# A lag of two steps between statistics and normalised rows in a pipelined normalise, aggregate and project stage

## The diff under test

The statistics of step j are now normalised in step j + 2, not j + 1; every later part of the stage has one step more of lag. The steps that are put among the last of the graph attention are moved by one to match, and the loop by itself begins at step 7. `ln_stats`, `rstd` and `nbias` have four buffers, and the waits that protect them look four back, in all four layer norms. No arithmetic is changed.

```diff
@@ -28,6 +28,7 @@
 EPS = 1e-5
 NEG = -1e30
 SLOPE = 0.2
+LN_RING = 4
 
 
 VECS = [("bih", 16), ("bg0", 1), ("b1", 2), ("g1", 2), ("be1", 2), ("b2", 1), ("g2", 1), ("be2", 1), ("a", 2)]
@@ -118,9 +119,9 @@
         bg1_all = sb("bg1_all", [P, P])
         deg = sb("deg", [P, CH])
         dinv = sb("dinv", [P, CH])
-        stats = sb("ln_stats", [P, 2, CH, 6])
-        rstd = sb("ln_rstd", [P, 2, CH])
-        nbias = sb("ln_bias", [P, 2, CH])
+        stats = sb("ln_stats", [P, LN_RING, CH, 6])
+        rstd = sb("ln_rstd", [P, LN_RING, CH])
+        nbias = sb("ln_bias", [P, LN_RING, CH])
         neg_half, d_eps = sb("neg_half", [P, CH]), sb("d_eps", [P, CH])
         quarter_d, sqrt_d = sb("quarter_d", [P, CH]), sb("sqrt_d", [P, CH])
         ln_d, ln_s, ln_q, ln_dd = (sb(f"ln_{k}", [P, CH]) for k in ("diff", "sum", "vars", "diff2"))
@@ -244,10 +245,10 @@
 
         def ln_stats(dve, st, lag, nth):
 
-            b, r = st.b(lag), st.ring(lag, 2)
+            b, r = st.b(lag), st.ring(lag, LN_RING)
             n = nth * NB + b
-            if nth or st.from_(lag, 2):
-                dve.wait_ge(ln_sums, n - 1)
+            if nth or st.from_(lag, LN_RING):
+                dve.wait_ge(ln_sums, n - LN_RING + 1)
             for c in range(CH):
                 i = dve.bn_stats(stats[:, r, c, :], X[:, bass.ds(b, 1), c, :].rearrange("p o d -> p (o d)"))
             i.then_inc(ln_stats_done, 1)
@@ -274,15 +275,15 @@
             pool.wait_ge(ln_dvar, n + 1)
             pool.tensor_tensor(ln_p[:, :], ln_v[:, :], neg_half[:, :], ALU.pow).then_inc(ln_root, 1)
             pool.wait_ge(ln_root, n + 1)
-            if nth or st.from_(lag, 2):
-                pool.wait_ge(ln_normed, n - 1)
+            if nth or st.from_(lag, LN_RING):
+                pool.wait_ge(ln_normed, n - LN_RING + 1)
             pool.tensor_tensor(rstd[:, r, :], ln_p[:, :], sqrt_d[:, :], ALU.mult).then_inc(ln_rstd, 1)
             pool.wait_ge(ln_rstd, n + 1)
             pool.tensor_tensor(nbias[:, r, :], ln_m[:, :], rstd[:, r, :], ALU.mult).then_inc(ln_scale_ready, 1)
 
         def ln_apply(act, st, lag, nth, ring):
 
-            b, r = st.b(lag), st.ring(lag, 2)
+            b, r = st.b(lag), st.ring(lag, LN_RING)
             n = nth * NB + b
             act.wait_ge(ln_scale_ready, n + 1)
             for c in range(CH):
@@ -410,7 +411,7 @@
         WITH_GCN = {2: range(4, 7), 3: range(7, 8), 4: range(8, 9), 5: range(9, 10), 6: range(10, 11), 7: range(11, 12),
                     8: range(12, 13), 9: range(13, 14), NB + 3: INPUT_WEIGHTS}
 
-        L2_EARLY = {NB: range(0, 1), NB + 1: range(1, 2), NB + 2: range(2, 4), NB + 3: range(4, 6)}
+        L2_EARLY = {NB: range(0, 2), NB + 1: range(2, 3), NB + 2: range(3, 5), NB + 3: range(5, 7)}
 
 
         @block.sync
@@ -733,19 +734,19 @@
                     pe.matmul(bank[2 + r][:, :], gat_v2[:, :], NT, start=True, stop=True).then_inc(gat["proj"], 1)
 
             def l2_step(st):
-                if st.has(2):
-                    b, r = st.b(2), st.ring(2, 2)
+                if st.has(3):
+                    b, r = st.b(3), st.ring(3, 2)
                     pe.wait_ge(l2_split, b + 1)
-                    if st.from_(2, 2):
+                    if st.from_(3, 2):
                         pe.wait_ge(l2_agg_split, b - 1)
                     for c in range(CH):
                         mm = product(pe, bank[r][:, :], (Nh[:, r, c, :], Nl[:, r, c, :]), (Ath[:, c, :], Atl[:, c, :]),
                                      c == 0, c == CH - 1)
                     mm.then_inc(l2_agg, 1)
-                if st.has(3):
-                    b, r = st.b(3), st.ring(3, 2)
+                if st.has(4):
+                    b, r = st.b(4), st.ring(4, 2)
                     pe.wait_ge(l2_agg_split, b + 1)
-                    if st.from_(3, 2):
+                    if st.from_(4, 2):
                         pe.wait_ge(l2_zkept, b - 1)
                     for h in range(HALVES):
                         mm = product(pe, bank[2 + 2 * r + h][:, :], (bn_wh[:, h, :], bn_wl[:, h, :]),
@@ -761,7 +762,7 @@
                     l2_step(Step(k, k))
             pe.wait_ge(all_gates, SUB[SKIP + 1])
             pipeline(pe, 8, 4, 4, gat_step, gat_between)
-            pipeline(pe, 6, 2, 3, l2_step, first=6)
+            pipeline(pe, 6, 2, 4, l2_step, first=7)
 
 
             def l2b_step(st):
@@ -990,18 +991,18 @@
                     ln_apply(act, st, 0, 1, 4)
 
             def l2_step(st):
-                if st.has(1):
-                    if st.from_(1, 2):
-                        act.wait_ge(l2_split, st.b(1) - 1)
-                    ln_apply(act, st, 1, 2, 2)
-                if st.has(2):
-                    b, r = st.b(2), st.ring(2, 2)
+                if st.has(2):
+                    if st.from_(2, 2):
+                        act.wait_ge(l2_split, st.b(2) - 1)
+                    ln_apply(act, st, 2, 2, 2)
+                if st.has(3):
+                    b, r = st.b(3), st.ring(3, 2)
                     act.wait_ge(l2_agg, b + 1)
-                    if st.from_(2, 2):
+                    if st.from_(3, 2):
                         act.wait_ge(l2_z, b - 1)
                     act.activation(Bh[:, r, :], bank[r][:, :], ACT.Copy).then_inc(l2_agg_hi, 1)
-                if st.has(3):
-                    b, r = st.b(3), st.ring(3, 2)
+                if st.has(4):
+                    b, r = st.b(4), st.ring(4, 2)
                     act.wait_ge(l2_z, b + 1)
                     for h in range(HALVES):
                         i = act.activation(z_kept(h, b), bank[2 + 2 * r + h][:, :], ACT.Copy)
@@ -1010,12 +1011,12 @@
                 if j == 0:
                     prepare(A_HAT)
                 for k in L2_EARLY.get(j, ()):
-                    if k == 1:
+                    if k == 2:
                         act.wait_ge(gat["ag_mm"], NB - 2)
                     l2_step(Step(k, k))
             act.wait_ge(h_split, SUB[SKIP + 1])
             pipeline(act, 8, 4, 4, gat_step, gat_between)
-            pipeline(act, 6, 2, 3, l2_step, first=6)
+            pipeline(act, 6, 2, 4, l2_step, first=7)
 
             def l2b_step(st):
                 b, r = st.b(0), st.ring(0, 2)
@@ -1404,22 +1405,22 @@
                     if isinstance(st.j, int) and st.j < NB:
                         dve.wait_ge(gat["final"], st.j + 1)
                     ln_stats(dve, st, 0, 2)
-                if st.has(1):
-                    b, r = st.b(1), st.ring(1, 2)
+                if st.has(2):
+                    b, r = st.b(2), st.ring(2, 2)
                     dve.wait_ge(ln_normed, 2 * NB + b + 1)
-                    if st.from_(1, 2):
+                    if st.from_(2, 2):
                         dve.wait_ge(l2_agg, b - 1)
                     dve.tensor_copy(Nh[:, r, :, :], N[:, r, :, :]).then_inc(l2_hi, 1)
                     dve.wait_ge(l2_hi, b + 1)
                     dve.tensor_tensor(Nl[:, r, :, :], N[:, r, :, :], Nh[:, r, :, :].bitcast(F32),
                                       ALU.subtract).then_inc(l2_split, 1)
-                if st.has(2):
-                    b, r = st.b(2), st.ring(2, 2)
+                if st.has(3):
+                    b, r = st.b(3), st.ring(3, 2)
                     dve.wait_ge(l2_agg_hi, b + 1)
                     dve.tensor_tensor(Bl[:, r, :], bank[r][:, :], Bh[:, r, :].bitcast(F32),
                                       ALU.subtract).then_inc(l2_agg_split, 1)
-                if st.has(3):
-                    b = st.b(3)
+                if st.has(4):
+                    b = st.b(4)
                     dve.wait_ge(l2_zkept, b + 1)
                     for h in range(HALVES):
                         i = dve.bn_stats(bst1[:, h, bass.ds(b, 1), :].rearrange("p o s -> p (o s)"), z_kept(h, b))
@@ -1443,7 +1444,7 @@
             pipeline(dve, 8, 4, 4, gat_step, gat_between)
 
             dve.wait_ge(gat["final"], NB)
-            pipeline(dve, 6, 2, 3, l2_step, first=6)
+            pipeline(dve, 6, 2, 4, l2_step, first=7)
 
             def bn_params(lo, hi_, gain, beta, bias, k):
 
```

## What the kernel has to compute

```python
def _layernorm(x, axis=-1, eps=1e-05):
    m = jnp.mean(x, axis=axis, keepdims=True)
    v = jnp.var(x, axis=axis, keepdims=True)
    return (x - m) / jnp.sqrt(v + eps)

h = jnp.maximum(_layernorm(x), 0.0);  x = x + L0(h, adj, ...)   # GCN and LSTM
h = jnp.maximum(_layernorm(x), 0.0);  x = x + L1(h, adj, ...)   # graph attention
h = jnp.maximum(_layernorm(x), 0.0);  x = x + L2(h, adj, ...)   # the stage of the change
h = jnp.maximum(_layernorm(x), 0.0);  x = x + L3(h, adj, ...)   # causal attention

def L2(features, A, W1, b1, g1, be1, W2, b2, g2, be2):
    A_norm = A + jnp.eye(n)
    ...
    agg = jnp.einsum('nm,bmd->bnd', A_hat, features)
    x = agg.reshape(-1, d)
    h = jax.nn.relu(_batchnorm(x @ W1.T + b1, g1, be1))   # statistics over all 16 batches
    out = _batchnorm(h @ W2.T + b2, g2, be2)
    return out.reshape(b, n, -1)
```

## The kernel as it stood

| what | before |
|---|---|
| median of three runs | 848.95 us |
| profiled execution | 847.78 us, span 846.1 us |
| PE busy | 760.5 us, 90% |
| DVE busy | 643.5 us, 76% |
| ACT busy | 580.1 us, 69% |
| POOL busy | 242.0 us, 29% |
| from 580 to 640 us, PE busy in each 10 us | 8.44, 9.21, 9.26, 8.74, 9.09, 9.38 us |
| granted TensorE clock in that stretch | 1.00 |

### Profiler output for the unedited kernel

How to read it: one execution, slowest core, us unless ns; L and a number is a source line. 1 busy time by engine, 2 the same in 40 slices (tenths; PEclk the granted TensorE clock), 3 DMA queues, 4 the chain that set the end, 5 groups by cost and what they waited for, 6 DMA issues and landing times.

```text
span 846.1 us, 12218 instructions
## 1 busy us (share of the span) xinstructions
PE 760.5 (90%) x3726; PEld 585.6 (69%) x3726; DVE 643.5 (76%) x1664; ACT 580.1 (69%) x1209; POOL 242.0 (29%) x737
## 2 busy tenths in 40 slices
PE   6999998989999999999479999998896948999986
PEld 5788887767889998878346666566663326777774
DVE  5888775787878887786979999867774646878773
ACT  4555554997676666665389999975664837777772
POOL 5544420000000000010655555255770023232310
PEclk9999999999999999999779999999997978999999
DMA  8500000000000000000000000001000000111111
GB/s 244 130 1 1 1 1 1 0 1 1 0 1 1 1 1 1 1 0 1 0 1 1 2 2 1 1 2 50 0 2 0 0 1 1 34 31 34 30 36 40
DMA packets 21466, 13.90 MB, mean 16 GB/s; under 512 B 749, under 2 KB 19866, under 8 KB 21402
## 3 DMA queue, kind: packets, MB, share of 16 engines
q1 hardware_dynamic: 21402, 13.13, 5.5%
HBM read 8.94 MB, written 4.19 MB: 16 GB/s over the span
## 4 chain that ended last, share of the span: by engine, by line
PE 66%; ACT 12%; DVE 12%; issue 6%; POOL 3%; DMA 0%; DVEq 0%; ACTq 0%; POOLq 0%
PE bank L296 11%; PE bank L691 11%; PE bank L298 10%; PE bank L297 10%; ACT scratch_f L896 5%; PE bank L773 4%; PE bank L517 4%; PE bank L659 3%; PE bank L663 3%; PE bank L660 3%; PE bank L709 3%; PE bank L697 2%; DVE scratch_f L1261 2%; ACT scratch_f L289 2%; PE bank L733 2%
## 5 line engine op out<-in xcount | busy, mean ns | idle before, releaser
L896 ACT ACTIVATE scratch_f<-bank,lstm_bias 128x512 f32<-128x512 f32 (+1 forms) x252 | 145.1, 638 | 23.5 <-PE bank L663 16.2
L289 ACT ACTIVATE scratch_f<-x_stream,ln_bias,ln_rstd 128x128 f32<-128x128 f32 x256 | 104.8, 482 | 44.9 <-POOL ln_bias L281 44.7
L487 POOL TENSOR_TENSOR scratch_f<-col_hi,col_lo 128x512 f32<-128x512 f32 x16 | 34.8, 2172 | 321.8 <-DVE col_lo L1277 252.3
L691 PE MATMUL bank<-scratch_f 128*128 128x512 f32 (+3 forms) x256 | 95.8, 517 | 4.2 <-DVE scratch_f L1310 4.2
L296 PE MATMUL bank<-col_hi,scratch_r 128*128 128x512 f32 (+1 forms) x252 | 93.4, 371 | 4.6 <-ACT scratch_f L896 3.1
L297 PE MATMUL bank<-col_lo,scratch_r 128*128 128x512 f32 (+1 forms) x252 | 92.9, 369 | 0.0
L298 PE MATMUL bank<-col_hi,scratch_r 128*128 128x512 f32 (+1 forms) x252 | 92.8, 368 | 0.0
L296 PE MATMUL bank<-adjT_hi,scratch_r 128*128 128x512 f32 x192 | 79.6, 414 | 9.2 <-DVE scratch_r L1414 6.1
L947 ACT ACTIVATE scratch_f<-scratch_f,soft_bias 128x512 f32<-128x512 f32 (+3 forms) x128 | 80.6, 632 | 0.0
L517 PE MATMUL bank<-ident,scratch_f 128*128 128x128 f32 x304 | 50.7, 295 | 31.1 <-ACT scratch_f L1056 15.9
L691 PEld LDWEIGHTS bank<-scratch_f 128*128 128x128 f32 x256 | 46.2, 190 | 43.9 <-issue 37.4
(11 more groups left out here) (192 smaller groups left out, 1911.1 us busy)
## 6 DMA issues: line engine op xcount, KB each, us to landing
x_stream<-in_x SPq DMA_DIRECT2D x16, 256.0 KB, 5.2
out_x<-x_stream SPq DMA_DIRECT2D x16, 256.0 KB, 2.3
adj_rows<-in_adj SPq DMA_DIRECT2D x2, 1024.0 KB, 5.4
scratch_f<-in_L_gnn_Whh SPq DMA_DIRECT2D x1, 768.0 KB, 10.2
scratch_f<-in_L_gnn_W SPq DMA_DIRECT2D x2, 128.0 KB, 2.4
scratch_f<-in_L_gnn_Wqkv SPq DMA_DIRECT2D x1, 192.0 KB, 2.8
scratch_f<-in_L_gnn_Wg SPq DMA_DIRECT2D x2, 64.0 KB, 5.0
gat_w<-in_L_gnn_W SPq DMA_DIRECT2D x1, 64.0 KB, 2.0
```

What stands on the lines that cost most here:

```text
L289: i = act.activation(N[:, st.ring(lag, ring), c, :], X[:, bass.ds(b, 1), c, :].rearrange("p o d -> p (o d)"), ACT.Relu, bias=nbias[:, r, c ...
L691: mm = pe.matmul(bank[7][:, t0:T], N[:, r, c, :], PT[:, c, t0:T], start=(c == 0), stop=(c == CH - 1))
L896: i = act.activation(tile_view(TG[:, k, g, :], p), tile_view(bank[4 * k + g], p), ACT.Tanh, bias=lstm_bias[:, p - 1, g:g + 1], scale=1.0 i ...
```

## Forecast, written ahead of the run

The prediction took PE's waits in a circle of 14.65 us for three batches as the loop's bound; 4.88 us a step would become 4.45, saving 5.6 us over 13 steps, giving 843.5 us, range 841.0 to 847.2.

## Timing with the edit

Change in run time: -0.88%.

| | before | after |
|---|---|---|
| median of four runs each | 849.56 us | 842.06 us |
| span of the profiled execution | 846.1 us | 841.0 us |
| two-layer stage, from the first batch statistics of the projections to their aggregate | 75.0 us | 69.1 us |
| loop, from the start of the attention's last matmul to that aggregate | 71.8 us | 65.3 us |
| from DVE's last addition at the head of an attention step to the attention's last matmul | 43.0 us | 43.7 us |

The ratio is 0.9912, 95% interval 0.9895 to 0.9930: 5.9 to 8.9 us faster, 7.5 us in the medians. The predicted 843.5 us lies 1.4 us from it. The busy times of PE and DVE are the same; a waiting time went away.

The account below looks back on a forecast made before the run.

Parts of the forecast that it names:

- the new circle: Two-layer loop: 4.4 us from a projection's copy to PE's start plus 4.5 us of matmuls, for two batches, 4.45 us a step.
- 13 steps of 0.43 us: Loop, batches 3 to 15: each step saves 0.43 us, 5.6 us in all, wholly on the path because batch norm waits.
- takes POOL and the row statistics out of the circle: Two-layer loop: ACT's factors belong to a batch measured a step earlier, so POOL's 4 us have a whole step.
- the old clock: Times in the kernel before: DVE's statistics end at 581.42 us, then the 1.20 us split, PE at about 582.65, not 588.39.
- one more set of row statistics: End of the graph attention: 0.8 us more DVE work, most fitting into idle DVE time, the last PE step unchanged.
- The feared way to a slower kernel: Loop and attention's end: circle keeps its length, attention's last rows delayed 0.8 to 1.5 us, about 850.2 us; chance of slower 0.04.

## Afterwards

### Why the prediction was right

**The main cause.** The change made the kernel 7.5 us faster (849.56 to 842.06 us, ratio 0.9912, interval 0.9895 to 0.9930), because one step more between a batch's row statistics and its normalised rows (the lag) took POOL's 4 us of layer-norm factors out of a circle of waits in the two-layer stage. A circle is a chain of waits that comes back to the same instruction some batches later. Before, PE's start on a batch hung on ACT's copy of an earlier projection, then DVE's batch statistics and row statistics, POOL, ACT, DVE's split of the normalised rows: 10.16 us, and with 4.49 us of matmuls 14.65 us for three batches, 4.88 us a step. After it 4.32 and 4.49 us serve two batches, 4.40 us a step. From the attention's last matmul to the aggregate of the batch statistics the loop fell from 71.8 to 65.3 us; 0.7 us of these 6.5 us are lost again just ahead of it, at the end of the attention.

**The lag does it, not the buffers.** With four buffers for statistics and factors and the old lag the loop took 72.0 us and the kernel 0.9985 of its time (0.9969 to 1.0000). With the new lag and two buffers the loop took 65.3 us, and side by side with the whole change it had the ratio 0.9927 against 0.9919. Four buffers are not needed for this gain: in the changed kernel POOL writes a batch's factors (595.79 us) 4.02 us after ACT has normalised the batch two before (591.77 us), which is the one whose buffer they would take, and with two buffers neither POOL nor DVE waits for a free one in the loop.

**POOL was on the path, and is not any more.** A factor chain 0.81 us shorter took 0.83 us off the circle before the change (14.65 to 13.82 us) and 3.7 us off the loop (71.8 to 68.1 us). In the changed kernel the same cut left the loop at 65.2 us. The 3.7 us are 0.28 us in each of 13 steps, a third of 0.83 us and not the whole: the mark of a circle that runs through three batches.

**The size, and some luck in it.** The prediction put the new circle at 4.4 us plus 4.5 us for two batches, 4.45 us a step, from the rows of the kernel before with POOL left out; measured were 4.32 and 4.49 us, 4.40 us a step. It counted 13 steps of 0.43 us, 5.6 us, and next to nothing for the end of the attention. The loop gave 6.5 us, of which 13 steps of 0.48 us make 6.2 us, and the end of the attention cost 0.7 us; the other 0.3 us of the loop are not traced to a step. Two small misses offset each other, so that the net of 5.8 us lies close to the 5.6 us. From DVE's last addition at the head of an attention step to the aggregate it takes 114.8 us in the kernel before and 115.0 us with four buffers alone; in the five traces with the new lag it takes 109.0 or 109.1 us. The medians differ by 7.5 us, and in a second timing of the same two kernels by 6.3 us (849.48 to 843.14 us, ratio 0.9919, interval 0.9900 to 0.9939); the spans of the profiled executions differ by 5.1 us. In the eight traces the time ahead of these marks varies from 530.7 to 533.9 us and the time behind them from 199.8 to 200.7 us, with no clear order between old and new lag, so nothing else is shown to have become faster.

**One step was put wrongly, without harm to the sum.** The prediction said that the change takes POOL and the row statistics out of the circle. The row statistics stay in it: they no longer feed the split, but they stand ahead of it in DVE's program order, and the chain after the change runs through them for 0.77 us. ACT's normalised rows were ready at 591.77 us and in the chain DVE's split of them begins at 592.34 us, behind the row statistics. The sum had counted DVE's statistics as running beside ACT's work, until the moment at which the old clock had them end, so the 4.4 us came out right.

**The price at the end of the attention was paid almost in full.** The prediction allowed 0.8 us for one more set of row statistics among the attention's last steps and said that most of it would fit into idle DVE time there. It did not. The chain runs through these statistics, one batch's before and two after:

```profile
547.00 0.78 DVE ln_stats L252 x4
...
548.38 1.55 DVE ln_stats L253 x8
```

Behind them in DVE's program order stand the attention's rows that ACT needs next, and ACT's wait for them grew from 1.42 to 2.19 us:

```profile
548.47 0.72 ACT L964 ACTIVATE scratch_f<-scratch_f,gat_s 128x512 f32<-128x512 f32 x1 [1.42 <-DVE row_top L1335]
...
550.62 0.72 ACT L965 ACTIVATE scratch_f<-scratch_f,gat_s 128x512 f32<-128x512 f32 x1 [2.19 <-DVE row_top L1336]
```

The attention's last matmul starts 43.0 us after DVE's last addition at the head of an attention step in all three traces with the old lag, and 43.7 or 43.8 us after it in all five with the new one. The first batch statistics of the stage hide this price: they come 39.8 us after that addition before and 39.9 us after, because in the kernel before they were themselves late behind POOL's factors (with the factor chain 0.81 us shorter they came at 39.1 us).

**DVE and POOL do disturb each other, off the path.** The feared way to a slower kernel was that the circle keeps its length because the two slow each other when they run closer together, while the statistics moved ahead delay the attention's last rows by 0.8 to 1.5 us. The delay came, with 0.7 us; the circle shortened all the same. In the changed kernel the POOL addition that starts 0.13 us after DVE's subtraction of two SBUF tensors takes 0.65 us, where it takes 0.20 us alone, and ends 0.06 us behind the subtraction; POOL's time for a batch stays at 3.85 us, under a step of 4.40 us. The Trainium skill's page "SBUF — State Buffer", section "SBUF: two separate sides", says that a DVE operation with two SBUF inputs and a GpSimd operation that reads SBUF take turns at a port pair, the one that comes second blocked for the whole instruction; these rows agree. In the kernel before such a stretch lay in the circle (a POOL addition of 0.64 us at 606.75 us, under a subtraction that ran from 606.62 to 607.33 us); in the changed kernel it falls into POOL's slack.

**What bounds the loop now.** In a running row one matmul starts 0.2335 us after another (34 of them from 593.82 to 601.76 us), so eighteen make 4.20 us, and 0.20 us of a step's 4.40 us are more than PE's own work: the circle of copy, DVE's two statistics, split and matmuls is still the longer one, by a little. Shortening it further, worth at most 13 times 0.20 us, about 2.6 us by this estimate, was not tried.

### What to carry to other kernels

Follow the chain once round and count how many batches it goes through before it comes back to the same place: the 10.16 us from a copy to PE's next start and the 4.49 us of matmuls behind them were one circle for three batches, and the time of a step is the circle over that count. Look for the next longest circle too. The chain of the kernel before also ran through one without PE, from DVE's row statistics over POOL, ACT and the split to the row statistics two batches later:

```profile
595.29 0.79 DVE ln_stats L252 x4
...
604.75 0.78 DVE ln_stats L252 x4
```

These 9.46 us for two batches are 4.73 us a step, so by this estimate a cut in PE's part alone would have gained 0.15 us a step; the lag relieves both, since POOL stands in both. One step more of lag helps when it cuts a slow producer out of such a circle. What remains is then predicted from the old rows, by leaving that producer out and taking the later of the branches that are left, program order included. The work that starts a step earlier has to be put somewhere, and there program order decides as well: 0.78 us of row statistics on an engine that was 76% busy fell on the path almost whole. More buffers by themselves gave nothing here, where no engine waited for a free one.

### What the runs showed of the hardware

A matmul that starts after a wait holds the next one up. In the changed kernel's timeline (start us, us):

```profile
592.94 0.39 PE L299 MATMUL bank<-scratch_r,bn_wl 128*128 128x512 f32 x1
593.48 0.50 PE L297 MATMUL bank<-adjT_hi,scratch_r 128*128 128x512 f32 x1
593.82 0.39 PE L298 MATMUL bank<-adjT_lo,scratch_r 128*128 128x512 f32 x1
```

The one behind it starts 0.34 us later, against 0.23 us in a running row; the chain, which goes by the modelled ends, shows 0.50 us against 0.23 us, in every kernel here. In the loop after the change this happens once in 36 matmuls. Two steps take 8.81 us where 36 matmuls at 0.2335 us would take 8.41 us: of the 0.40 us, 0.31 us are the wait itself (0.54 us from 592.94 to 593.48, where 0.23 us are usual) and 0.11 us the slower start. What the 0.11 us consist of was not tried.

DVE's copy of the normalised rows to fp32r, with one SBUF input, goes with a longer POOL operation too: in the kernel before, a POOL multiplication that starts 0.03 us into the copy (606.16 to 606.59 us) takes 0.44 us and ends 0.04 us behind it. Under DVE's subtraction with one input in PSUM (593.35 to 594.03 us of the changed kernel) POOL's operations of this size take their 0.20 us.
